# Two graph blocks on eight cores: dummy matmuls, normalisation by head, a shorter last turn, and graph scores over all 128 rows

**Profiler page.** How to read it: one execution, slowest core, us unless ns; L and a number is a source line. 1 busy time by engine, 2 the same in 40 slices (tenths; PEclk the granted TensorE clock), 3 DMA queues, 4 the chain that set the end, 5 groups by cost and what they waited for, 6 DMA issues and landing times.

```text
span 305.4 us, 7407 instructions; the slowest of 8 cores (301.9 to 305.4 us)
## 1 busy us (share of the span) xinstructions
PE 273.7 (90%) x2492; PEld 240.2 (79%) x2492; DVE 270.7 (89%) x1011; ACT 244.8 (80%) x858; POOL 221.3 (72%) x397
## 2 busy tenths in 40 slices
PE   3799999999999999999899999999999999975461
PEld 3699889798888898989798898979898878763350
DVE  2746999899989998999899999999899988999973
ACT  1436765699969999799789997889799989997861
POOL 2995999761989989986988788966684549775320
PEclk9999999999999999999999999999999999999755
DMA  6993787200000002000000000000000000000001
GB/s 149 244 210 95 196 232 211 64 3 0 3 0 2 1 2 80 1 3 0 2 0 3 3 0 2 0 3 2 2 26 2 28 2 2 26 27 3 26 26 52
DMA packets 16741, 13.25 MB, mean 43 GB/s; under 512 B 2240, under 2 KB 16704, under 8 KB 16704
## 3 DMA queue, kind: packets, MB, share of 16 engines
q1 hardware_dynamic: 16704, 12.79, 15.8%
HBM read 11.21 MB, written 1.57 MB: 42 GB/s over the span
## 4 chain that ended last, share of the span: by engine, by line
PE 32%; POOL 28%; DVE 26%; ACT 8%; issue 3%; DMA 2%; SPq 0%; POOLq 0%; DVEq 0%; ACTq 0%
PE psum L2827 11%; PE psum L2848 8%; POOL LA L413 5%; DVE LG L1854 5%; PE psum L2902 5%; POOL prod L375 4%; DVE psum L1848 4%; DVE LA L1777 3%; POOL w_lo L345 3%; POOL x L368 3%; DVE sd L1829 2%; PE psum L2820 2%; PE psum L2898 2%; ACT LA L1051 2%; PE psum L2908 2%
## 5 line engine op out<-in xcount | busy, mean ns | idle before, releaser
L1082 ACT ACTIVATE LG<-LG,neg_max 128x128 f32<-128x128 f32 x192 | 74.4, 397 | 2.4 <-DVE neg_max L1854 2.2
L1854 DVE CUSTOM_DVE_ANT_0 LG<-psum,LG 128x128 f32<-128x128 f32 x192 | 43.6, 284 | 0.3
L1051 ACT ACTIVATE LA<-LA,neg_max 128x128 f32<-128x128 f32 x96 | 37.2, 395 | 2.2 <-DVE neg_max L1777 1.9
L1082 ACT ACTIVATION_READ_ACCUMULATOR LG<-LG,neg_max 128x1 f32 x192 | 37.6, 196 | 0.0
L1848 DVE COPY_PREDICATED_SCALAR psum<-no_edge,no_edge_score 128x512 f32 x48 | 34.1, 745 | 1.8 <-PE psum L2898 1.5
L2902 PE MATMUL psum<-idf,LG 128*128 128x128 f32 x192 | 30.5, 293 | 4.5 <-ACT LG L1082 3.6
L413 POOL TENSOR_SCALAR LA<-LA,rden 128x128 f32<-128x128 f32 x60 | 23.0, 404 | 12.4 <-DVE rden L1785 12.3
L375 POOL TENSOR_TENSOR prod<-th,vec 128x384 f32<-128x384 f32 x27 | 27.7, 1041 | 5.9 <-ACT th L1068 5.8
L2902 PEld LDWEIGHTS psum<-idf,LG 128*128 128x128 f32 x192 | 23.4, 150 | 8.3 <-ACT LG L1082 4.6
L2848 PE MATMUL psum<-hT_hi,w_hi 128*128 128x256 f32 x144 | 27.2, 299 | 1.2 <-DVE hT_lo L1767 1.2
L1074 ACT ACTIVATE LG<-psum 128x512 f32<-128x512 f32 x43 | 25.0, 595 | 3.5 <-DVE psum L1848 3.3
(11 more groups left out here) (138 smaller groups left out, 844.3 us busy)
## 6 DMA issues: line engine op xcount, KB each, us to landing
stage<-w_hg SPq DMA_DIRECT2D x8, 288.0 KB, 6.2
vec<-vecs SPq DMA_DIRECT2D x12, 192.0 KB, 7.4
stage<-w_vf SPq DMA_DIRECT2D x6, 288.0 KB, 5.1
x<-x SPq DMA_DIRECT2D x8, 192.0 KB, 5.5
out<-x SPq DMA_DIRECT2D x8, 192.0 KB, 1.9
stage<-w_qk SPq DMA_DIRECT2D x6, 192.0 KB, 5.9
LG<-w_qk SPq DMA_DIRECT2D x4, 192.0 KB, 5.2
PTG<-w_qk SPq DMA_DIRECT2D x2, 192.0 KB, 5.9
```

What stands on the lines that cost most here:

```text
L1051: last = act.activation(head, head, ACT.Exp, scale=-1.0, bias=neg_max[:, 0, h:h + 1], accum_out=rsum[:, h:h + 1])
L1082: last = act.activation(head, head, ACT.Exp, scale=-1.0, bias=neg_max[:, 1, a:a + 1], accum_out=den[:, a:a + 1])
L1854: last = dve.tensor_tensor_reduce(head, bank(f"z{q}", n)[:, a % 4 * N:(a % 4 + 1) * N], head, -1.0, HUGE, ALU.add, ALU.min, neg_max[:, 1, ...
```

**Old kernel.**

| | us |
|---|---|
| median of 3 runs (lowest to highest) | 306.71 (306.24 to 307.38) |
| the profiled execution, its own time | 307.19 |
| span of the profiled core | 305.4 |
| spans of the 8 cores | 301.9 to 305.4 |
| PE busy (share) | 273.7 (90%) |
| DVE busy (share) | 270.7 (89%) |
| ACT busy (share) | 244.8 (80%) |
| POOL busy (share) | 221.3 (72%) |

**Task.**

```python
def _L0_gnn_ref(seq_inputs, ..., graph_mask):            # 6 heads of 64
    scores = jnp.einsum('bhqd,bhkd->bhqk', q, k) / np.sqrt(HEAD_SIZE)
    probs = jax.nn.softmax(scores + bias, axis=-1)       # bias is 0 or -9e15
    ctx = jnp.einsum('bhqk,bhkd->bhqd', probs, v)
    return ctx @ Wf + bf

def _L1_gnn_ref(feat_in, adj, W, b, w_src, w_dst, H_w, H_b):   # 12 heads of 32
    h = jnp.einsum('bnd,ade->bane', feat_in, W)
    th = jnp.tanh(h)
    attn = attn_src + jnp.swapaxes(attn_dst, 2, 3)       # th @ w_src, th @ w_dst
    attn = jnp.where(attn >= 0, attn, LEAKY_ALPHA * attn)
    attn = jnp.where(mask, jnp.float32(-999.0), attn)
    attn = jax.nn.softmax(attn, axis=-1)
    feat_out = jax.nn.elu(jnp.einsum('banm,bame->bane', attn, h) + b)
    gate = jax.nn.sigmoid(feat_in @ H_w.T + H_b)
    return gate * feat_out + (1.0 - gate) * feat_in

# layers 0 and 2 are of the first kind, 1 and 3 of the second
h = jnp.maximum(_layernorm(x, axis=-1), 0.0)
x = x + _L0_gnn_ref(h, ...)
```

**Modification.** The diff cut to its core. The order of the steps in all five lists and the choice of PSUM banks are new as well, and some steps change their engine: on DVE there are 16 `qe` for 7 before, 7 `p_norm` for 6, 7 `g_prod` for 5, 8 `gpt_copy` for 12, no `gc_copy` for 3, no `less_h` for 3, and 3 `mix_in` for 1. `g_sdT` is now 10 times on ACT and 6 times on DVE.

```diff
-        sdT = sb("sdT", [ROWS, 2, N], BF16)
-        sdR = sb("sdR", [ROWS, 2, 4, N], BF16)
+        sdT = sb("sdT", [128, 2, QUADS, N], BF16)
+        sdR = sb("sdR", [128, 2, 4, N], BF16)
...
+            def fill_dummy():
+                dve.memset(y[:, 0:N], 1.0).then_inc(s["dummy"], 1)
+
+            def zero_pads():
+                dve.memset(sdT[:], 0.0)
+                dve.memset(sdR[ROWS:128], 0.0)
...
             def warm(n):
-                for _ in range(12):
-                    last = pe.transpose(bank("warm", 0)[:, 0:128], idf[:], idf[:])
-                last
+                for _ in range(14):
+                    last = pe.matmul(bank("warm", 0)[:, 0:N], y[:, 0:N], y[:, 0:N], start=True, stop=True)
+                last.then_inc(s["warm"], 1)
+            def warm_again(n):
+                for _ in range(4):
+                    last = pe.matmul(bank("warm1", 0)[:, 0:N], y[:, 0:N], y[:, 0:N], start=True, stop=True)
+                last.then_inc(s["warm1"], 1)
...
             def z_ps(q, n):
-                rows = slice(q * GROUP, (q + 1) * GROUP)
-                pe.matmul(bank(f"z{q}", n), sdT[rows, n % 2, :], sdR[rows, n % 2, :, :].rearrange("p a n -> p (a n)"), start=True, stop=True).then_inc(s["z_ps"], 1)
+                pe.matmul(bank(f"z{q}", n), sdT[:, n % 2, q, :], sdR[:, n % 2, :, :].rearrange("p a n -> p (a n)"), start=True, stop=True).then_inc(s["zf_ps"], 1)
...
             def g_sdT(n):
-                act.activation(sdT[:, n % 2, :], part_rows(n)[:, 0, :], ACT.Copy).then_inc(s["g_sdT"], 1)
+                for q in range(QUADS):
+                    rows = slice(q * GROUP, (q + 1) * GROUP)
+                    last = act.activation(sdT[rows, n % 2, q, :], part_rows(n)[rows, 0, :], ACT.Copy)
+                last.then_inc(s["g_sdT_ACT"], 1)
...
             def p_norm(n):
-                dve.tensor_tensor(by_row(LA), by_row(LA), rden[:].unsqueeze(2).broadcast_to([128, MH, N]), ALU.mult).then_inc(s["p_norm_DVE"], 1)
+                for i in range(MH):
+                    last = dve.tensor_scalar(LA[:, i * N:(i + 1) * N], LA[:, i * N:(i + 1) * N], rden[:, i:i + 1], 0.0, ALU.mult, ALU.add)
+                last.then_inc(s["p_norm_DVE"], 1)
...
+            # turn 15 alone: exp without accum_out, the sums on DVE, and x + h - (1 + h) * gate made ahead of the last step
+            def z_exp_alone(q, n):
+                for a in range(4 * q, 4 * q + 4):
+                    head = LG[:, a * N:(a + 1) * N]
+                    last = act.activation(head, head, ACT.Exp, scale=-1.0, bias=neg_max[:, 1, a:a + 1])
+                last.then_inc(s["zq_exp"], 1)
+            def z_row_sums(q, n):
+                dve.tensor_reduce(den[:, 4 * q:4 * q + 4], quad(LG, q).rearrange("p (a n) -> p a n", a=4), AX.X, ALU.add).then_inc(s["zq_sum"], 1)
+            def t_gate(n):
+                dve.scalar_tensor_tensor(hM[:, 0, :], hG[:, n % HELD, :], 1.0, gate[:, n % GATES, :], ALU.add, ALU.mult).then_inc(s["t_gate"], 1)
+            def x_less(n):
+                pool.tensor_tensor(x1[:, n % B, :], x1[:, n % B, :], hM[:, 0, :], ALU.subtract).then_inc(s["x_less"], 1)
+            def mixed_last(n):
+                dve.tensor_tensor(ey[:], ey[:], gate[:, n % GATES, :], ALU.mult).then_inc(s["mixed_last"], 1)
```

More of the change, by code:

```diff
@@ L514, in _ @@
+            pool.wait_ge(s["hi_ACT"], 8)
+            rest_weights("q2", 1)
+            pool.wait_ge(s["hi_ACT"], 9)
+            rest_weights("q3", 1)
+            xb(3)
             pool.wait_ge(vec_in[0][2], 16)
@@ L554, in _ @@
             g_sd3(1)
+            pool.wait_ge(s["g_h"], 3)
+            xf(2)
+            g_sigmoid(0)
+            bias_mask(5)
             mask_edges(2)
@@ L832, in _ @@
-            g_prod(0, 9)
-            g_prod(1, 9)
-            pool.wait_ge(s["m_mv"], 15)
+            pool.wait_ge(s["w"], 8)
+            less_h(7)
+            g_var(10)
             m_var(14)
-            xf(9)
-            pool.wait_ge(s["m_var_POOL"], 10)
+            pool.wait_ge(s["g_var_POOL"], 9)
+            g_rstd(10)
+            pool.wait_ge(s["g_sd"], 10)
+            g_hi3(9)
+            pool.wait_ge(s["g_rstd"], 11)
+            g_shift(10)
+            pool.wait_ge(s["g_hi3_POOL"], 9)
@@ L1192, in _ @@
             z_small(0, 0)
-            g_gate(0)
+            act.wait_ge(s["z_masked"], 3)
+            z_small(1, 0)
+            z_small(2, 0)
             act.wait_ge(s["h_ps"], 2)
             g_th(1)
-            act.wait_ge(s["z_masked"], 2)
-            z_small(2, 0)
             act.wait_ge(s["c_ps"], 4)
             round_cT(3)
-            act.wait_ge(s["z_masked"], 3)
-            z_small(1, 0)
             act.wait_ge(s["z_max"], 1)
             z_exp(0, 0)
-            act.wait_ge(s["g_gadd"], 2)
+            act.wait_ge(s["z_max"], 2)
+            z_exp(2, 0)
+            act.wait_ge(s["qk"], 17)
+            qe(0, 2)
+            act.wait_ge(s["g_shift_POOL"], 1)
+            g_h(2)
+            act.wait_ge(s["z_max"], 3)
+            z_exp(1, 0)
+            act.wait_ge(s["sdT_ps"], 2)
+            g_sdT(1)
+            act.wait_ge(s["gpt_ps"], 2)
+            gpt_copy(2, 0)
+            act.wait_ge(s["gpt_ps"], 3)
+            gpt_copy(1, 0)
             g_gate(1)
@@ L1474, in _ @@
             m_hi(12)
+            act.wait_ge(s["s_max"], 12)
+            s_exp(11)
+            act.wait_ge(s["m_hT"], 14)
+            m_hi(13)
+            act.wait_ge(s["z_masked"], 25)
+            z_small(2, 8)
+            act.wait_ge(s["z_masked"], 26)
+            z_small(0, 8)
+            g_gate(8)
+            g_th(9)
+            act.wait_ge(s["z_max"], 25)
+            z_exp(2, 8)
             act.wait_ge(s["x2_POOL"], 7)
@@ L1578, in _ @@
+            qe(3, 7)
+            act.wait_ge(s["g_gadd"], 12)
+            g_gate(11)
+            qe(2, 7)
+            act.wait_ge(s["g_shift_POOL"], 11)
+            g_h(12)
+            act.wait_ge(s["gpt_ps"], 31)
+            gpt_copy(2, 10)
+            act.wait_ge(s["gpt_ps"], 32)
+            gpt_copy(1, 10)
             act.wait_ge(s["pt_ps"], 14)
             pt_copy(13)
-            qe(0, 7)
+            act.wait_ge(s["g_hT"], 13)
+            g_hi(12)
+            act.wait_ge(s["gpt_ps"], 33)
@@ L1884, in g_hi, with g_sdT @@
-            def g_hi(n):
-                dve.tensor_copy(gT_hi[:], chunks(bank("gT", n))).then_inc(s["g_hi_DVE"], 1)
-            def less_h(n):
-                dve.tensor_tensor(ey[:], ey[:], hG[:, n % HELD, :], ALU.subtract).then_inc(s["d_DVE"], 1)
-            def g_sd3(n):
+            def g_sdT(n):
+                for q in range(QUADS):
+                    rows = slice(q * GROUP, (q + 1) * GROUP)
+                    last = dve.tensor_copy(sdT[rows, n % 2, q, :], part_rows(n)[rows, 0, :])
+                last.then_inc(s["g_sdT_DVE"], 1)
@@ L2075, in _ @@
             g_gadd(0)
-            dve.wait_ge(s["g_sdT"], 1)
+            dve.wait_ge(s["g_rest2"], 1)
+            g_sd3(0)
+            m_h(7)
+            dve.wait_ge(s["s_exp"], 4)
+            p_rden(3)
+            dve.wait_ge(s["o_ps"], 3)
+            attended(2)
+            dve.wait_ge(s["p_rden"], 4)
+            p_norm(3)
+            dve.wait_ge(s["g_sdT_ACT"], 1)
             g_sdR(0)
-            dve.wait_ge(s["g_hi_ACT"], 2)
+            dve.wait_ge(s["qk"], 15)
+            qe(4, 2)
@@ L2088, in _ @@
             z_max(0, 0)
-            dve.wait_ge(s["z_small_ACT"], 2)
+            dve.wait_ge(s["z_small_ACT"], 3)
             z_max(2, 0)
+            dve.wait_ge(s["g_th"], 2)
+            g_prod(1, 1)
             dve.wait_ge(s["cT_hi_ACT"], 3)
             rest_cT(3)
+            dve.wait_ge(s["g_prod_POOL"], 2)
+            dve.wait_ge(s["g_prod_DVE"], 2)
+            g_sd(1)
+            g_haug(1)
+            z_max(1, 0)
+            dve.wait_ge(s["qk"], 18)
+            qe(5, 2)
             dve.wait_ge(s["gate_ps"], 2)
@@ L2161, in _ @@
             p_rden(5)
+            dve.wait_ge(s["x1"], 5)
+            g_stats(4)
+            dve.wait_ge(s["g_sdT_ACT"], 3)
+            g_sdR(2)
+            dve.wait_ge(s["m_hi_ACT"], 7)
+            m_lo(7)
+            dve.wait_ge(s["x2_POOL"], 1)
+            m_stats(8)
+            dve.wait_ge(s["g_stats"], 5)
+            g_mv(4)
             dve.wait_ge(s["m_stats"], 9)
             m_mv(8)
-            dve.wait_ge(s["m_hi_ACT"], 7)
-            m_lo(6)
-            dve.wait_ge(s["x1"], 5)
@@ L2200, in _ @@
-            dve.wait_ge(s["z_small_ACT"], 8)
-            z_max(1, 2)
+            dve.wait_ge(s["y_exp"], 2)
+            elu_plus(1)
+            dve.wait_ge(s["zf_ps"], 9)
+            z_masked(1, 2)
+            dve.wait_ge(s["g_prod_POOL"], 6)
+            g_sd(3)
+            dve.wait_ge(s["qk"], 19)
+            qe(2, 3)
+            dve.wait_ge(s["z_small_ACT"], 8)
+            z_max(2, 2)
+            dve.wait_ge(s["z_small_ACT"], 9)
+            z_max(1, 2)
+            dve.wait_ge(s["d"], 2)
@@ L2274, in _ @@
+            mixed(2)
```

(320 more changed lines are left out.)

3110 lines of the change are left out of this document (1401 added, 1709 removed), and 43 rows, old and new, of the table BANKS.

**Forecast.** TensorE was taken to bound the middle, latency the start and end. 306.7 - 1.5 (dummies) + 0.7 (padding) - 0.6 (subtraction) - 0.4 (accumulator reads) - 1.3 (order of last steps) = 303.6 us, range 299 to 308.5.

**Effect.** The edit cost 1.6% of the run time.

The kernel after the change took 311.56 us (median of 4 runs, 311.05 to 312.83) beside 306.57 us for the kernel before (306.24 to 307.38). The ratio is 1.0165, with a 95% interval of 1.0128 to 1.0201: about 5 us slower. 303.6 us was forecast, in a range of 299 to 308.5. The eight cores span 306.6 to 308.2 us, where they spanned 301.9 to 305.4 before.

The account below looks back on a forecast made before the run.

Parts of the forecast that it names:

- normalisation by head: Normalisation done 7 times on VectorE; claimed to change little, with no term in the sum.
- the bound of the middle: Stretch 100 to 140 us: TensorE busy 39.87 of 40, VectorE 38.42, ScalarE 35.85, so TensorE was said to bound it.
- The padded score operands: Middle: 32 more copies, 8.6 us on ScalarE and VectorE, mostly covered by other turns; charged 0.7 us.
- nothing comes off TensorE: Middle: the score matmuls keep 512 columns and 398 ns each, so TensorE's time was claimed not to fall.
- The dummies: Start: dummy matmuls not waiting for the identity, and four more, should take back about 1.5 of 2.8 us.
- weights that arrive late: Start: the reason given for the rest of the 2.8 us not coming back.
- The subtraction: End: the subtraction of L1888, 0.57 us, leaves the final chain; counted as 0.6 us gained.
- The last turn as a whole: End: gains of 0.6 us for the subtraction, 0.4 for the accumulator reads and 1.3 for the order of steps.
- the accumulator reads: End: 12 reads of 196 ns, 2.4 us of ScalarE, go; only some 0.4 us was on the path.
- the new order of its steps: Last stretch, with 2.98 us of matmuls at clock 0.50: the new order may give another 1.3 us.
- The way to the other side: Middle: VectorE takes some 4 us net more work and TensorE waits for it; 310 us; slower had chance 0.19.

**Why the prediction was wrong.**

The main cause of the slower time is the normalisation by head on VectorE. With it put back to one wide operation the changed kernel lost 4.6 of its 5 us (1.0014 of the kernel before, for 1.0165), and alone in the old kernel it cost 3.8 us (1.0125, 1.0101 to 1.0148). It took the time past the end of the forecast range. It is not the whole distance to the forecast: the gains that were forecast beside it didn't come either.

- **The forecast said that normalisation by head changes little, and gave it no term in the sum: this step failed, and it decided the outcome.** No reason was given; the amount of data is the same. The wide operation took 1.19 us a turn, six small ones 2.46. In a free moment six of them would take 1.26 us (an estimate: five at one every 196 ns, and the last of 278). The rest is waiting: a small operation that starts beside one of GpSimd's larger ones can stay open until that ends, 1.52 us beside a 1.42 us subtraction, and 1.03 to 1.05 us beside operations of 1.0 us. With six operations GpSimd's next one gets in between again. The trace after agrees with the Trainium skill, SBUF — State Buffer, section "Who interferes with whom", in that the operations wait whole: VectorE and GpSimd share a pair of SBUF ports, the first to issue has it for its whole instruction, and the other is blocked. Who came first the trace does not show: the operation of 1.52 us is recorded as starting 0.02 us before the subtraction, and it waited. By the list in that section of the Trainium skill tensor_scalar can contend, and tensor_tensor with both inputs in SBUF does. The run bears that out: six tensor_tensor operations in place of the six tensor_scalars took 18.0 us for 17.2, and the kernel as long (1.0165).
- **TensorE was taken as the bound of the middle, so VectorE's longer operations should have been covered.** They were in part. Of the seven calls the four before 62 us cost 0.8 us in the end, as the splitting of the weights on GpSimd and the weight loads keep the kernel back there in any case; in the old order they cost 3.3 us. The call at 241 us took 3.1 us, TensorE waited 1.84 us for it, and the cores were 3.1 us later behind it. The row that warned was the one of GpSimd, 27.61 us busy of the 30 between 30 and 60 us before the change: small operations on VectorE met one of GpSimd's in most calls.
- **The padded score operands were to charge 0.7 us: the sign was wrong.** The copies were sized well: 32 of them more, 8.0 us on ScalarE and 3.8 on VectorE for 4.3 before. But "nothing comes off TensorE" missed that the score matmuls sit between others. With the 96-row operands put back in the changed kernel it was 1.8 us slower, and 2.3 us in the one with the wide normalisation: a lone 32-row matmul between ones of 128 rows held TensorE up by 0.28 us, and the new order leaves 23 of the 48 on each core alone, where the old one left 11. The Trainium skill, TensorEngine Tiling (Array Packing), section "Key Properties", says that a change of tiling mode drains the TensorEngine; the trace agrees, if the 32-row matmul counts as another mode. The duration of a matmul in the groups (398 and 392 ns) doesn't show it; the time to the next start does.
- **The dummies were to give back 1.5 us: the mechanism was right, the size too large.** The first 54 projections took 6.5 us for 9.0 with the dummies alone, but the whole kernel gained 0.4 us by its ratio (0.9988, 0.9968 to 1.0008) and 1.0 us in the trace from 42 us on. The forecast put the part that is lost down to weights that arrive late. That is near what the traces show: the chain of the old kernel runs through GpSimd's work from 29.8 to 54.2 us, much of it the splitting of weights.
- **The subtraction was to leave the final chain, 0.6 us: it did, and the time came back.** In its place x - (1 + h) x gate is made by GpSimd beside the last chain. Beside it the ELU step took 1.27 us for 0.56 on all eight cores. From the start of the last normalised sums to the end all eight cores took 6.03 to 6.17 us, for 5.90 to 5.98 before. The chain before, then VectorE and GpSimd after:

```profile
300.76 0.57 DVE ey L1870
```

```profile
303.45 1.27 DVE L1881 SCALAR_TENSOR_TENSOR ey<-ey,y 128x384 f32<-128x384 f32 x1 [0.22 <-ACT ey L1101]
304.75 0.56 DVE L1909 TENSOR_TENSOR ey<-ey,gate 128x384 f32<-128x384 f32 x1
```

```profile
303.31 0.99 POOL L425 TENSOR_TENSOR x<-x,hM 128x384 f32<-128x384 f32 x1 [1.16 <-DVE hM L1906]
```

- **The last turn as a whole was to gain 2.3 us: 0.6 by the subtraction, 0.4 by the accumulator reads and 1.3 by the new order of its steps. This failed as well.** From `sdR` of turn 15 to the end the changed kernel took 20.1 us for 19.8 before (medians of the eight cores), and 21.5 with the normalisation and the score operands put back. With both put back, so with the new order, the dummies and the last turn alone, the kernel took 1.0090 of the time of the kernel before, 2.8 us more. Which steps of the new order cost it was not separated by a run. The accumulator reads (0.4 us was forecast) were not measured by themselves either.
- **The way to the other side** named VectorE as too full, with 310 us. The engine was right, but it put the load down to more work, four microseconds of it. The measured cause is waiting inside operations, which the busy time counts as work. That its time lies near the measured one is luck.

From the forecast to the measured time, in us: 303.6; +4.6 for the normalisation by head, which had no term; -3.0 for the padding (-2.3 in place of +0.7); +6.6 for dummies, last turn and order together (+2.8 in place of -3.8): 311.8. The three measured terms are differences of the same four ratios, so that they add up to the measured 311.6 proves nothing; their sizes are the finding.

**What to carry to other kernels.**

Where VectorE and GpSimd both work on SBUF, count VectorE's operations and not only its data: one wide operation waits for GpSimd once, six small ones can wait again and again. The sign in a profile is a median far below the mean (278 and 475 ns here), with the longest ones ending where a GpSimd operation ends. Where such a wait counts is told by the finished run and not by TensorE's waits alone: here four calls with 5.2 us of waits behind them cost 0.8 us, and one with 1.8 us cost 3.1. A step taken off the last chain and given to GpSimd should be finished before the chain's next VectorE operation, and a small matmul is priced by the time between the starts of its neighbours.

**What the runs showed of the hardware.**

- A 128x128 tensor_scalar on VectorE with float32 in SBUF took 273 ns free, and up to 1522 ns beside GpSimd. GpSimd's 128x1 power (L332, 0.55 us) did not hold it up: three operations went on beside it, one every 196 ns.
- Zeroed rows made a lone matmul cheaper in its surroundings: 128 rows with three quarters of them zero, against 32 rows, saved 0.28 us at a place between matmuls of 128 rows and 384 columns, and 1.8 to 2.3 us in the kernel with 48 of them. Three together were dearer for it, 1.36 us for 1.13: 32-row ones of different rows start within 0.01 us of one another.
- Before the change the 256-column matmuls ran one every 0.21 us until 17.6 us and one every 0.113 us from there. At one column a cycle, an estimate, the first is the pace of 1.2 GHz (256 / 0.213 us), the second near that of 2.4 GHz. The granted clock reads 1.00 for the whole stretch from 10 to 30 us. With dummies from 1.04 us on all of them ran at 0.115 to 0.12, even with 2.9 us of idle TensorE between the dummies and the first transposes.
